# Unread products on TensorE in eight places, attention in two lanes, an fp32 LSTM recurrence, a shorter routing and an exit in halves, in a fused graph and mixture-of-experts kernel

## What was changed

1. New stage Warm: TensorE multiplies the identity by one of its columns, broadcast to 512, into a bank that is free, and nobody reads the result. It stands in eight places: before the second group's attention (22 products), before its LSTM for window 2 (5), and before the down products of both groups in layer 1 (6 and 4), layer 2 (13 and 8) and layer 3 (8 and 7).
2. The first group's attention is two stages of two graphs each, and the second takes two banks of the other group; half of its norm is made by VectorE.
3. The LSTMs for windows 3 and 4 keep their recurrent weights and the state between steps in fp32, with one product for three. Split leaves out the halves that nobody reads.
4. Routing has fewer steps on small tiles: two weights come from one tanh, and the renormed layer no longer divides twice.
5. The last mixture's exit (copy, turn back, add, store) goes in two halves.
6. TURNS has a new order throughout.

```diff
+class Warm(Stage):
+    def __init__(self, chip, bank, free, last, before=()):
+        self.chip, self.bank, self.free, self.last, self.before = chip, bank, free, last, list(before)
+        self.ticks = 1 + PRODUCTS[count_of(chip, "warms", 1)]
...
+    def pe(self, pe, t):
+        chip = self.chip
+        if t == 0:
+            pe.wait_ge(*self.free)
+            return
+        pe.matmul(self.bank, chip.ident_r[:, :], chip.ident_r[:, 0:1].to_broadcast([P, COLS]), start=True, stop=True)
...
+PRODUCTS = (22, 5, 6, 4, 13, 8, 8, 7)
...
+        warms = [Warm(chip, chip.sides[1].psum[:, 0:COLS], (setup.identities, 1), attentions[0], [(setup, 1)]),
+                 Warm(chip, chip.down[1][:, :], mixtures[1].done, lstms[1][1], [(mixtures[1].tail, mixtures[1].tail.ticks - 1)])]
+        for g in range(GROUPS):
+            lstm = lstms[g][-1]
+            warms.append(Warm(chip, chip.down[g][:, :], lstm.done, mixtures[GROUPS + g].down, [(lstm, lstm.ticks - 1)]))
+        for n in range(1, 3):
+            for former, mixture in zip(mixtures[n * GROUPS:(n + 1) * GROUPS], mixtures[(n + 1) * GROUPS:]):
+                warms.append(Warm(chip, mixture.bank[:, :], former.done, mixture.down,
+                                  [(former.tail, former.tail.ticks - 1)]))
+        for warm in warms:
+            warm.last.first_needs = [*warm.last.first_needs, (warm, warm.ticks - 1)]
...
+                if early:
+                    other = chip.sides[1].banks
+                    stages = [Attention(side, norm, side.banks[:2], range(GB // 2))]
+                    beside = [Attention(side, norm, other[1:], range(GB // 2, GB), 1)]
+                    lanes.append(Row("lane", beside, (norm, norm.ticks - 1)))
...
     def from_state(self, pe, s):
+        if self.plain:
+            pe.wait_ge(self.step, self.steps[s])
+            for gates in self.groups(s):
+                for j in gates:
+                    mm = pe.matmul(self.bank(j, s, s + 1), self.weight(1, self.WHOLE, j), self.cols(self.whole),
+                                   start=False, stop=True, skip_group_check=True)
+                mm.then_inc(self.filled, 1)
+            return
...
+            if s < self.p - 1 and self.plain:
+                dve.scalar_tensor_tensor(out=whole, in0=o, scalar=1.0, in1=tanh, op0=ALU.add, op1=ALU.mult)\
+                    .then_inc(self.step, 1)
+                return
...
+            else:
+                act.activation(self.side.total[:, :], self.side.shifted[:, :, 0], ACT.Tanh, scale=0.5).then_inc(self.exp_ready, 1)
...
-            if renormed:
-                then(dve.reduce_sum(self.side.total[:, :], self.side.pair[:, :, :], AX.X))
-                wait_steps()
-                then(dve.tensor_scalar(self.side.total[:, :], self.side.total[:, :], 1e-12, None, ALU.max))
...
+                for k, sign in ((0, -0.5), (1, 0.5)):
+                    weighed = then(dve.tensor_scalar(pair[:, :, k], side.total[:, :], sign, 0.5, ALU.mult, ALU.add))
...
+            for n in range(self.parts):
+                act.activation(self.cols(mix.side.out_t, n), self.cols(mix.bank, n), ACT.Copy).then_inc(mix.out_ready, 1)
```

More of the change, by code:

```diff
@@ L211, in needs, with all_needs @@
         return []
+    def all_needs(self, t):
+        return self.needs(t) + (list(self.first_needs) if t == 0 else [])
+    first_needs = ()
     def pe(self, pe, t):
@@ L408, in __init__ @@
         self.lows_before = list(weights.lows)
-        self.pooled = [bool(pooled(c)) for c in range(self.n)]
+        self.whole, self.halved = whole, [c not in unused and c not in whole for c in range(self.n)]
+        self.pooled = [bool(pooled(c)) if self.halved[c] else None for c in range(self.n)]
         self.load = None
         self.loads_before = weights.loads
-        weights.chunks += self.n
+        self.highs = [0 if c in unused else 1 for c in range(self.n)]
+        weights.chunks += sum(self.highs)
         weights.loads += 1
@@ L425, in wait_ready, with high_done @@
                 pe.wait_ge(self.w.low_ready[engine], done)
+        if self.whole:
+            pe.wait_ge(self.w.high_ready, self.high_done(c))
+    def high_done(self, c):
+        return self.before + sum(self.highs[:c + 1])
     def act(self, act, t):
@@ L433, in act @@
                 cols = slice(t * COLS + first, t * COLS + last)
-                op = act.activation(self.w.high[:, cols], self.w.raw[:, cols], ACT.Copy, scale=scale)
+                scaled = self.w.high[:, cols] if self.halved[t] else self.w.raw[:, cols]
+                op = act.activation(scaled, self.w.raw[:, cols], ACT.Copy, scale=scale)
             op.then_inc(self.w.high_ready, 1)
     def low_half(self, engine, c):
-        engine.wait_ge(self.w.high_ready, self.before + c + 1)
+        engine.wait_ge(self.w.high_ready, self.high_done(c))
         for first, last, scale in self.scales:
@@ L481, with __init__ @@
     ticks = 4
-    def __init__(self, side, g, after):
+    def __init__(self, side, g, after, shared=False):
         self.side, self.chip, self.g, self.after = side, side.chip, g, after
         self.n = count_of(side, "norms", 1)
+        self.own = [shared and b >= GB // 2 for b in range(GB)]
+        self.xn_before = [count_of(side, f"xn{engine}", self.own.count(bool(engine))) for engine in range(2)]
         self.stats_step = side.sem("stats_step")
@@ L488, in __init__, with wait_xn @@
         self.negated = side.sem("mean_negated")
-        self.xn_ready = side.sem("xn_ready")
-    def wait_xn(self, engine, b=GB - 1):
-        engine.wait_ge(self.xn_ready, self.n * GB + b + 1)
+        self.xn_ready = [side.sem("xn_ready"), side.sem("xn_ready_vector")]
+    def wait_xn(self, engine, b=None):
+        for maker in range(2):
+            done = self.own[:GB if b is None else b + 1].count(bool(maker))
+            if done and (b is None or self.own[b] == bool(maker)):
+                engine.wait_ge(self.xn_ready[maker], self.xn_before[maker] + done)
     def dve(self, dve, t):
@@ L507, in dve @@
             op.then_inc(self.stats_step, 1)
+        if t == 3 and any(self.own):
+            dve.wait_ge(self.rstd_step, self.n * 3 + 2)
+            for b in range(GB):
+                if self.own[b]:
+                    dve.tensor_scalar(tile_of(side.xn, b), chip.graph(self.g, b), side.means[:, b, 0:1], side.rstd[:, b:b + 1],
+                                      ALU.subtract, ALU.mult).then_inc(self.xn_ready[1], 1)
     def act(self, act, t):
@@ L541, in add_bias, with turn @@
     pool.tensor_tensor(x, x, chip.const(bias).unsqueeze(1).to_broadcast([P, GB, P]), ALU.add).then_inc(done, 1)
-def turn(pe, chip, fill, source, norm=None):
+def turn(pe, chip, fill, source, norm=None, graphs=range(GB)):
     fill.wait_free(pe)
-    for b in range(GB):
+    for b in graphs:
         if norm:
@@ L571, in __init__, with cols, by_graph, small @@
         self.minus_max = side.var_eps
+    def cols(self, buf):
+        return buf[:, self.graphs[0] * P:(self.graphs[-1] + 1) * P]
+    def by_graph(self, buf):
+        return self.cols(buf).rearrange("p (b d) -> p b d", d=P)
+    def small(self, buf):
+        return buf[:, self.graphs[0]:self.graphs[-1] + 1]
     def pe(self, pe, t):
@@ L585, in pe @@
             self.scores.wait_free(pe)
-            for b in range(GB):
+            for b in self.graphs:
                 hb = tile_of(self.ht, b)
@@ L657, in pool @@
     def pool(self, pool, t):
-        if t == 1:
+        if t == 1 and not self.lane:
             pool.wait_ge(self.chip.setup.constants_loaded, 16)
@@ L679, in __init__ @@
         E = layer.E
-        self.full = layer.weighting != "pair"
+        self.full = layer.weighting == "probs"
         self.steps = 0
@@ L684, in __init__ @@
         self.A_END = 1 + self.full
-        self.STEPS = self.A_END + 5 + 4 * (layer.weighting == "renormed") + 2
+        self.STEPS = self.A_END + (7 if self.full else 6)
         self.before = count_of(side, "route_steps", self.STEPS)
@@ L767, in then @@
             self.steps += 1
[L769 to L773, removed]
+            return self.before + self.steps
         if t == 5:
@@ L809, in weigh @@
-            then(dve.tensor_tensor(hot, hot, self.side.pair[:, :, :].unsqueeze(3).to_broadcast([P, GB, 2, E]), ALU.mult))
-            wait_steps()
-            twice = self.side.weights_twice[:, :].rearrange("p (b n e) -> p b n e", b=GB, n=2)[:, :, :, 0:E]
+            if self.full:
+                summed = then(dve.reduce_sum(side.total[:, :], side.all_exp[:, :, 0:E], AX.X))
+            else:
+                for k, sign in ((0, -0.5), (1, 0.5)):
+                    weighed = then(dve.tensor_scalar(pair[:, :, k], side.total[:, :], sign, 0.5, ALU.mult, ALU.add))
@@ new lines, in weigh @@
+            dve.wait_ge(self.top_step, self.n * 2 + 2)
+            copied = then(dve.tensor_copy(side.top_atf[:, :, :], side.top_at[:, :, 0:2]))
+            if self.full:
+                dve.wait_ge(self.step, summed)
```

(77 more changed lines are left out.)

161 lines of the change are left out of this document (77 added, 84 removed).

## The program it belongs to

```python
x = x + attention(_layernorm(x), adj)                 # masked softmax over nodes
x = x + moe0(_layernorm(x))                           # 8 experts, hidden 512, relu, top 2
x = x + skip_lstm(_layernorm(x), adj)                 # two convolutions, then the LSTMs below
x = x + moe1(_layernorm(x))                           # 8 experts, hidden 128, gelu, top 2 renormed
x = x + edge_attention(_layernorm(x), src, dst)       # 256 edges, 4 heads
x = x + moe2(_layernorm(x))                           # 16 experts, hidden 256, relu, top 2, layernorm inside
x = x + hops(_layernorm(x), adj)                      # 3 weighted hops
x = x + moe3(_layernorm(x))                           # 8 experts, hidden 256, gelu, top 2 of full softmax

# in skip_lstm:
for p in range(1, MAX_SKIP + 1):                      # 1 to 4
    nw = Tv // p
    wins = h[:, :nw * p, :].reshape(Bv * nw, p, Hd)
    last = _lstm_last(Wih[p - 1], Whh[p - 1], bih[p - 1], bhh[p - 1], wins)
    idx = jnp.arange(nw) * p + (p - 1)
    h = h.at[:, idx, :].set(last.reshape(Bv, nw, Hd))
# one step: g = x_t @ Wih.T + h @ Whh.T + bias; i, f, gg, o = split(g)
#           c = sigmoid(f) * c + sigmoid(i) * tanh(gg); h = sigmoid(o) * tanh(c)
```

## The kernel as it stood

| | before |
|---|---|
| profiled execution, us | 497.92 |
| span of the slowest core, us | 496.4 |
| spans of all cores, us | 486.0 to 496.4 |
| busy: PE / PEld / DVE / ACT / POOL | 87% / 68% / 71% / 64% / 38% |
| PE matmul instructions | 1987 |
| chain that ended last: PE / DVE / issue / ACT / DMA | 60% / 15% / 9% / 7% / 5% |
| mean granted TensorE clock, slowest core | 0.917 |

### Its profile

One profiled execution on the slowest core, in us unless ns is written; L12 is line 12 of the kernel. 1 busy time (PEld: TensorE's weight loads), 2 busy tenths in 40 slices (PEclk: granted clock), 3 DMA queues, 4 the chain that ended last, 5 costly groups with the idle time before them and its releaser, 6 DMA issues.

```text
span 496.4 us, 8530 instructions; the slowest of 8 cores (486.0 to 496.4 us)
## 1 busy us (share of the span) xinstructions
PE 431.8 (87%) x1987; PEld 339.4 (68%) x1987; DVE 351.5 (71%) x881; ACT 317.9 (64%) x645; POOL 188.1 (38%) x188
## 2 busy tenths in 40 slices
PE   2756989999999987789779978999999998699897
PEld 2445757676778866687648747788888876466685
DVE  2876889888668755666845653788896886678674
ACT  1444767776677565667657635568775675388884
POOL 2433355555323311300430431257375565332543
PEclk9965899999999997789977985999999999599999
DMA  7930310021100180000110000522144110020601
GB/s 209 337 125 2 87 42 24 0 63 47 43 2 0 36 297 9 0 2 2 40 46 1 1 2 0 188 61 75 49 146 148 65 45 1 1 65 3 170 23 42
DMA packets 10833, 31.01 MB, mean 62 GB/s; under 512 B 1249, under 2 KB 1377, under 8 KB 9122
## 3 DMA queue, kind: packets, MB, share of 16 engines
q1 hardware_dynamic: 10786, 30.47, 19.7%
HBM read 29.81 MB, written 0.66 MB: 61 GB/s over the span
## 4 chain that ended last, share of the span: by engine, by line
PE 60%; DVE 15%; issue 9%; ACT 7%; DMA 5%; POOL 2%; DVEq 1%; SPq 0%; ACTq 0%; POOLq 0%
PE group_psum L922 7%; PE group_psum L1149 7%; PE group_psum L1150 6%; PE group_psum L1151 6%; PE group_psum L924 6%; PE group_psum L923 6%; PE group_psum L1376 3%; DVE group_work L1076 3%; PE group_psum L1396 2%; PE group_psum L550 2%; DMA x_all<-in_x 2%; PE group_psum L1382 2%; PE group_psum L704 1%; PE group_psum L1751 1%; PE group_psum L1830 1%
## 5 line engine op out<-in xcount | busy, mean ns | idle before, releaser
L1106 POOL TENSOR_TENSOR group_hid_low<-group_work,group_hid_high 128x512 fp32r<-128x512 f32 x88 | 120.5, 1375 | 197.8 <-ACT group_hid_high L1089 197.5
L1089 ACT ACTIVATE group_hid_high<-group_work 128x512 fp32r<-128x512 f32 x176 | 106.3, 626 | 28.5 <-DVE group_work L1076 21.4
L1039 ACT ACTIVATE group_psum<-group_psum,constants 128x512 f32<-128x512 f32 x80 | 52.0, 654 | 31.2 <-PE group_psum L924 30.7
L922 PE MATMUL group_psum<-tokens_high,big_high 128*128 128x512 f32 x128 | 55.8, 436 | 3.8 <-DVE group_work L1073 1.9
L1149 PE MATMUL group_psum<-group_hid_high,big_high 128*128 128x512 f32 x128 | 52.4, 409 | 1.4 <-DVE group_hid_low L1104 1.0
L924 PE MATMUL group_psum<-tokens_high,big_low 128*128 128x512 f32 x128 | 51.8, 405 | 0.0
L923 PE MATMUL group_psum<-tokens_low,big_high 128*128 128x512 f32 x128 | 51.6, 403 | 0.0
L1150 PE MATMUL group_psum<-group_hid_low,big_high 128*128 128x512 f32 x128 | 50.4, 394 | 0.0
L1151 PE MATMUL group_psum<-group_hid_high,big_low 128*128 128x512 f32 x128 | 50.3, 393 | 0.0
L1104 DVE SCALAR_TENSOR_TENSOR group_hid_low<-group_work,group_hid_high 128x512 fp32r<-128x512 f32 x56 | 41.8, 751 | 1.1 <-ACT group_hid_high L1089 1.0
L1076 DVE TENSOR_TENSOR group_work<-group_psum,small_high 128x512 f32<-128x512 f32 x40 | 27.5, 688 | 16.6 <-ACT group_psum L1039 8.3
(11 more groups left out here) (289 smaller groups left out, 1003.8 us busy)
## 6 DMA issues: line engine op xcount, KB each, us to landing
big_raw<-in_experts SPq DMA_DIRECT2D x8, 1024.0 KB, 12.0
small_raw<-group_rows SPq DMA_DIRECT2D x27, 256.0 KB, 3.5
small_high<-group_rows SPq DMA_DIRECT2D x27, 256.0 KB, 3.3
mid_raw<-in_lstm SPq DMA_DIRECT2D x2, 1024.0 KB, 21.9
mid_raw<-in_experts SPq DMA_DIRECT2D x2, 1024.0 KB, 6.1
small_raw<-in_experts SPq DMA_DIRECT2D x1, 1024.0 KB, 4.9
constants<-in_constants SPq DMA_DIRECT2D x1, 972.5 KB, 7.7
x_all<-in_x SPq DMA_DIRECT2D x2, 256.0 KB, 5.6
```

The source lines that it names most:

```text
L922: pe.matmul(bank, w.high[:, mix.first(k)], high_x, start=True, stop=False)
L1039: act.activation(mix.raw_hidden(k), mix.product(k), mix.layer.act, bias=mix.bias(k)).then_inc(mix.hid_ready, 1)
L1089: act.activation(mix.halves(k)[0], mix.hidden(k), ACT.Relu if mix.rectified[k] else ACT.Copy).then_inc(mix.high_ready, 1)
L1106: return engine.tensor_tensor(low, mix.hidden(k), high.bitcast(F32), ALU.subtract)
```

## Forecast, written ahead of the run

TensorE limits from 320 to 400 us; elsewhere the two groups' chains leave it waiting and its clock drops. Gains of 7, 4, 3, 3, 0.6 and 1 us sum to 18 to 19 us: 479 us, range 466 to 490 us.

## On the chip

The edit saved 6.8% of the run time.

The changed kernel took 462.7 us (median of 4 runs, 462.28 to 463.99 us) beside 496.4 us for the kernel before: 33.7 us less, a ratio of 0.932 (95% interval 0.929 to 0.935). In a later set of runs it took 464.2 us beside 495.1 us, ratio 0.936 (0.929 to 0.943). All medians here leave out slow executions, in which the cores of one die or both show a lower granted clock than usual (the kernel before had one of 535.7 us in the first set, and its median with it is 497.0 us).

A forecast was written before the change was run, and what follows sets the result against it.

The forecast's parts named there:

- The clock: Stretches at lowered clock (20-60, 190-320, 420-440 us): 13 us regained by added products, 6 us of displaced work, net 7 us.
- The LSTM: Per LSTM step, twelve products become four and two vector operations go: 0.3 to 0.5 us for ten steps, 4 us altogether.
- The routing: Routing loses one to five small vector operations in a chain waited for about six times: 3 us.
- The new order of issue: The changed order in which the stages are issued, counted as 1 us.
- Lanes: Two lanes overlap exponentials and nearby vector operations with the other half's products, before anything else can fill TensorE: 3 us.
- exit: The last mixture's exit made in halves: 0.6 us.
- The way to a slower end: Added products delay real work without holding the clock, and both groups wait together: 505 us; slower by over 2%, chance 0.04.

## Looking back

### Why the prediction was right on the clock's net gain and wrong on the total

The forecast was 479 us with a range of 466 to 490 us; the kernel took 462.7 us. The direction held and the size did not: 18 to 19 us were expected, 31 to 34 us came. The main cause of the measured outcome is not one part but four that add up. Undone singly or left over, they measured: the new order of issue with the two lanes and the exit in halves 10 us, the shorter routing 8.5 to 10 us, the unread products 7 to 9 us, the fp32 recurrence of the LSTM with fewer halves of its weights 5 to 6 us. With the last three undone together the kernel took 485.4 us beside 464.2 us for the changed kernel and 495.1 us for the one before.

- The clock. The forecast set 13 us regained from slowed work against 6 us lost to the added products, 7 us net, and the net was right. With all unread products left out the kernel took 471.3 us, 7 to 9 us more, and the cores' mean clocks fell from 0.97 to 1.00 to between 0.93 and 0.95. The two terms were not measured apart, so that they are right one by one is not shown. With only the 22 products at the start kept it took 471.2 us: the seven later places are worth 7 to 8.5 us, and what the first gives is lost in the spread of 4 us. "TensorE: Matmul & The Clock Gate" in the Trainium skill (section "Wait — 56ns, not 53.3ns?") has 512-column products start 426.7 ns apart cold and 215.7 ns warm. This case's traces agree for the lower clock, with 0.43 us; at full clock they show 0.23 us, and that is what counts here.
- The LSTM, forecast at 4 us, was slightly small. Back in halves it took 468.8 us, 5 to 6 us more. The forecast gave 0.3 to 0.5 us a step to shorter products and to two vector operations that go. In the second group's last step the twelve products hold TensorE for 1.30 us and the four fp32 ones for 0.81 us, which is the whole gain of 0.5 us there. The vector operations gave nothing in that step: they ran while TensorE was at the first eight products. At 0.5 us for each of ten steps the size came out near all the same.
- The routing, forecast at 3 us, is the first step that failed. It counted small vector operations in a chain waited for about six times. With the routing of before the kernel took 472.7 us, 8.5 to 10 us more. Two things were left out of the sum. First, ScalarE's tables: the kernel before had an exponential among the Gelu activations of layer 1, and there each change between the two is a load of 1.28 us, which holds up everything behind it in ScalarE's fixed order, the other group's work too. TensorE stood for 3.4 us for that. With an exponential in place of the tanh and nothing else changed the kernel took 466.9 us, 2.7 us more than the changed kernel beside it. The page "ScalarE activation tables: per-element evaluation and per-set limits" of the Trainium skill (section "What a function is on this engine") gives 1283 ns for the load between functions of different sets and no switch within one; the traces agree, with 1283 ns on every load and none between tanh and Gelu. Second, place: a chain costs its length where TensorE has nothing else, and that was between 225 and 240 us, at the passage from layer 1 to layer 2. By the end of layer 1 the old routing was 7.0 us behind there, and the exponential alone 5.7 us. The loads are thus most of the cost in layer 1, but only some 3 us of the whole; where the other 6 to 7 us come from is known by subtraction alone.
- The new order of issue, forecast at 1 us with nothing behind the figure, is the second and larger step that failed. Lanes, exit and order were put at 3, 0.6 and 1 us; together they measured 10 us. None of the three was undone alone. By the traces the exit gave about the 0.6 us: from the start of the last down product to the end of the span passed 4.7 us with it and 5.1 us before. The lanes fit their 3 us: with the products, the routing and the LSTM undone the first group's attention ended 2.8 us sooner than before. By subtraction that leaves 6 to 7 us for the order. It acts at the start. Before the change VectorE copied tables between the first group's statistics and their aggregation, and did ten operations for later layers (L313 to L331) ahead of the first routing. With the new order these come behind it, and the statistics are aggregated as soon as they are there. VectorE before, and then with the new order but the old routing, the old LSTM and no unread products:

```profile
31.36 0.87 DVE L501 BATCH_NORM_STATS2 group_stats<-x_all 128x6 f32<-128x128 f32 x4
32.14 0.41 DVE L1634 COPY edge_src_t<-group_psum 128x256 f32<-128x256 f32 x1
32.65 0.42 DVE L1635 COPY mid_early<-group_psum 128x256 f32<-128x256 f32 x1
33.25 0.38 DVE L506 BATCH_NORM_AGGREGATE group_means<-group_stats 128x2 f32<-128x6 f32 x4 [0.17 <-DVE mid_early L1635]
```

```profile
28.17 0.87 DVE L519 BATCH_NORM_STATS2 group_stats<-x_all 128x6 f32<-128x128 f32 x4 [0.17 <-DVE x_all L689]
29.14 0.38 DVE L524 BATCH_NORM_AGGREGATE group_means<-group_stats 128x2 f32<-128x6 f32 x4
```

  So the first group's routing weights are there at 41.9 us for 48.4 us, and by 60 us 12 hidden tiles have had their first up product for 8. Of these 6.5 us, 3.2 us are the earlier attention. The moved operations themselves gave only 0.7 us, since splits of weights took their place on VectorE (from the statistics to L737 or L773, which makes the low half of the tokens, it is 7.8 us before and 7.1 us after). Another 1.7 us are two tiny operations of the routing that took 1.09 and 1.00 us before, while GpSimd was at work:

```profile
44.24 1.26 POOL L443 TENSOR_TENSOR big_low<-big_raw,big_high 128x512 fp32r<-128x512 f32 x1 [2.76 <-ACT big_high L434]
44.44 1.09 DVE L798 TENSOR_TENSOR group_pair<-group_pair,group_inverse 128x8 f32<-128x8 f32 x1
45.46 1.09 POOL L541 TENSOR_TENSOR x_all<-x_all,constants 128x512 f32<-128x512 f32 x1
45.63 1.00 DVE L809 TENSOR_TENSOR group_hot<-group_hot,group_pair 128x64 f32<-128x64 f32 x1
```

```profile
40.14 0.17 DVE L834 TENSOR_TENSOR group_pair<-group_pair,group_inverse 128x8 f32<-128x8 f32 x1
40.41 0.23 DVE L845 TENSOR_TENSOR group_hot<-group_hot,group_pair 128x64 f32<-128x64 f32 x1
```

  From there the lead grows to 11 us by 85 us, for TensorE waits less and runs at a higher clock, without any unread product: between 40 and 60 us the clock is 0.99 for 0.69, and between 60 and 80 us TensorE is busy for 19.3 us for 17.5 us. An order cannot be priced by the operations it moves; what counts is which chain they stood in front of and what runs beside them. Which of the moves gives how much was not tried.
- The way to a slower end, added products ahead of real work with no effect on the clock, did not occur: the clock rose on every core.

### What to carry to other kernels

In a kernel with a fixed order of issue over two interleaved groups, price a chain by where it stands: look for the stretch in which TensorE has no other work, and there count everything in the chain and ahead of it in each engine's queue, table loads and the other group's operations included. A change of activation function that avoids a table load next to Gelu can pay where a chain is waited for: the loads cost 5.7 us at one place here, of which 2.7 us reached the end. When operations leave a chain, look whether the engine that reads their result was waiting for it: in the LSTM's last step it was not. Products whose only use is to keep TensorE busy paid here; the gain, 7 to 9 us, was about a tenth of the 80 us that the clock had been low. That slowed work often overlaps with waits is the likely reason, not one measured by itself.

### What the runs showed of the hardware that was not expected

- Tanh beside Gelu needed no table load, an exponential beside Gelu needed one on each side: 7 loads in all with tanh, 9 with the exponential, each 1283 ns.
- The next activation started 0.02 us after such a load ended (235.03 to 235.05 us).
- Operations on tiny tiles can take over four times as long: in the first routing before the change two steps on 8 and 64 columns took 1.09 and 1.00 us, with the new order 0.17 and 0.23 us. Each of the two long ones began while GpSimd worked on a tile of 512 columns and ended within 0.1 us of that operation's end (45.53 and 45.50 us, 46.63 and 46.55 us), and with the new order GpSimd had nothing at that point. That it held them up is likely, but was not tested.
- A delay need not persist: with the exponential the kernel was 5.7 us behind at the end of layer 1 and 2.6 us behind at the last exit.
